# Expert weight preparation on a fixed two-step rhythm instead of a hand-made table

### What is the reference?

```python
def body(acc, p):
    wf1, ws1, hf1, mg1, bb1, wf2, ws2, hf2, mg2, bb2, ge = p
    W1 = wf1 + mg1 * ws1 + hf1
    h = jnp.square(jnp.maximum(flat_x @ W1 + bb1, 0.0))
    W2 = wf2 + mg2 * ws2 + hf2
    y = h @ W2 + bb2
    return (acc + ge[:, None] * y, None)
```

### What does the change do?

All seven dictionaries are replaced by formulas. Expert e now has its fast load in step 2e-1, the accumulation of the up part and both slow loads in step 2e, the accumulation of the down part and the up combination in step 2e+1, and the down combination in step 2e+2. Before, experts 1 to 3 had fast loads in steps 0, 1 and 2 and the later ones one in every third step. The number and the size of all transfers and operations stay the same. The last combination is in step 16 in place of 17, the first in step 1 in place of 0.

```diff
-        FAST_AT = {0: 1, 1: 2, 2: 3, 5: 4, 8: 5, 11: 6, 14: 7}
-        HEBB_UP_AT = {1: 1, 2: 2, 3: 3, 6: 4, 9: 5, 12: 6, 15: 7}
-        HEBB_DOWN_AT = {1: 1, 3: 2, 4: 3, 7: 4, 10: 5, 13: 6, 16: 7}
-        SLOW_UP_AT = {0: 1, 2: 2, 4: 3, 7: 4, 10: 5, 12: 6, 14: 7}
-        SLOW_DOWN_AT = {0: 1, 2: 2, 5: 3, 8: 4, 11: 5, 13: 6, 15: 7}
-        UP_AT = {0: 0, 2: 1, 4: 2, 6: 3, 9: 4, 12: 5, 14: 6, 16: 7}
+        FAST_AT = {2 * e - 1: e for e in range(1, E)}
+        HEBB_UP_AT = {2 * e: e for e in range(1, E)}
+        HEBB_DOWN_AT = {2 * e + 1: e for e in range(1, E)}
+        SLOW_UP_AT = {2 * e: e for e in range(1, E)}
+        SLOW_DOWN_AT = {2 * e: e for e in range(1, E)}
+        UP_AT = {2 * e + 1: e for e in range(E)}
         UP_AT_OF = {e: s for s, e in UP_AT.items()}
-        DOWN_AT = {0: 0, 2: 1, 4: 2, 7: 3, 10: 4, 13: 5, 15: 6, 17: 7}
+        DOWN_AT = {2 * e + 2: e for e in range(E)}
         DOWN_AT_OF = {e: s for s, e in DOWN_AT.items()}
```

### Where does the old version spend its time?

How to read it: one execution, slowest core, us unless ns; L and a number is a source line. 1 busy time by engine, 2 the same in 40 slices (tenths; PEclk the granted TensorE clock), 3 DMA queues, 4 the chain that set the end, 5 groups by cost and what they waited for, 6 DMA issues and landing times.

```text
span 693.2 us, 15146 instructions
## 1 busy us (share of the span) xinstructions
PE 600.5 (87%) x4492; PEld 501.4 (72%) x4493; DVE 415.2 (60%) x1200; ACT 303.1 (44%) x964; POOL 283.5 (41%) x390
## 2 busy tenths in 40 slices
PE   5753469979999997999997999997899999999991
PEld 5753457757676675766775668997799999999980
DVE  6241614645786877888686665656865655555560
ACT  1222104343564564666363445553455455544540
POOL 6030102232227455555635345475553433334332
PEclk9785565575996999999799568998999999999996
DMA  9484677773665565676556441232243222222221
GB/s 221 104 189 126 175 191 128 192 124 72 150 172 128 127 187 115 131 210 129 148 119 171 83 88 51 44 63 43 49 98 59 45 38 45 46 46 40 40 24 18
DMA packets 75769, 73.26 MB, mean 106 GB/s; under 512 B 17002, under 2 KB 64678, under 8 KB 75670
## 3 DMA queue, kind: packets, MB, share of 16 engines
q1 hardware_dynamic: 48664, 51.99, 28.2%
q0 software_dynamic: 25536, 19.66, 18.7%
q10 hardware_dynamic: 1508, 0.87, 0.6%
HBM read 44.72 MB, written 15.95 MB: 88 GB/s over the span
## 4 chain that ended last, share of the span: by engine, by line
PE 33%; DMA 29%; SPq 13%; issue 9%; DVE 6%; POOL 5%; ACT 3%; POOLq 1%; DVEq 0%; ACTq 0%
DMA out_rows<-probs,gate_row 21%; PE pQ L719 5%; PE pQ L841 4%; PE pV L650 3%; PE pS L687 3%; DMA qpack<-mT 3%; DMA experts<-in_L_tok_W 3%; PE pT L599 2%; SPq L473 2%; PE pT L701 2%; SPq L408 2%; PE pS L830 2%; PE pS L825 2%; SPq L441 2%; SPq L526 2%
## 5 line engine op out<-in xcount | busy, mean ns | idle before, releaser
L1014 ACT ACTIVATE probs<-pT 89x356 f32<-89x356 f32 x192 | 88.3, 463 | 151.9 <-PE pT L701 151.6
L1798 POOL DMA_INDIRECT out_rows<-probs,gate_row x52 | 87.0, 1673 | 138.2 <-DMA out_rows<-probs,gate_row 103.1
L1464 DVE TENSOR_REDUCE mx<-pS 89x2 f32<-89x356 f32 x192 | 95.8, 520 | 50.3 <-PE pS L687 48.6
L841 PE MATMUL pQ<-experts,vboth 128*128 x624 | 111.0, 327 | 0.9 <-DVE vboth L1562 0.9
L687 PE MATMUL pS<-kdiag,qpack 96*89 96x356 f32 x192 | 78.3, 412 | 33.9 <-DMA kdiag<-qk_lo 19.9
L841 PEld LDWEIGHTS pQ<-experts,vboth 128*128 128x128 f32 x624 | 100.9, 191 | 1.5 <-issue 1.3
L1558 DVE TENSOR_TENSOR vboth<-stage_s 128x384 f32<-128x384 f32 x104 | 57.8, 559 | 45.7 <-ACT stage_s L1081 45.6
L701 PE MATMUL pT<-qpack,kdiag 98*89 98x178 f32 x384 | 74.4, 289 | 8.5 <-ACT probs L1014 5.6
L1683 POOL DMA_INDIRECT slots<-slot_rows,rowi x64 | 67.5, 1055 | 23.7 <-issue 21.3
L701 PEld LDWEIGHTS pT<-qpack,kdiag 98*89 98x89 f32 x384 | 64.6, 187 | 15.6 <-ACT probs L1014 7.1
L687 PEld LDWEIGHTS pS<-kdiag,qpack 96*89 96x89 f32 x192 | 36.0, 190 | 45.2 <-DMA kdiag<-qk_lo 21.1
(11 more groups left out here) (272 smaller groups left out, 1255.1 us busy)
## 6 DMA issues: line engine op xcount, KB each, us to landing
xs<-slots SPq DMA_DIRECT2D x52, 97.0 KB, 2.0
experts<-in_L_ffn_w_fast SPq DMA_DIRECT2D x8, 576.0 KB
experts<-in_L_ffn_h_fast POOLq DMA_DIRECT2D x8, 576.0 KB, 11.2
stage_s<-in_L_ffn_w_slow SPq DMA_DIRECT2D x8, 576.0 KB, 4.6
qpack<-qk_hi SPq DMA_DIRECT2D x32, 133.5 KB, 3.5
kdiag<-qk_hi SPq DMA_DIRECT2D x64, 66.8 KB, 3.6
experts<-in_L_ffn_w_fast SPq DMA_DIRECT2D x8, 384.0 KB
experts<-in_L_ffn_h_fast POOLq DMA_DIRECT2D x8, 384.0 KB, 5.5
```

Source lines behind the costliest of these rows:

```text
L841: last = mm(pQ[:, 0:C], hid[par][:, k * 128:(k + 1) * 128], experts[:, bass.ds(ew, 1), c0:c0 + C].rearrange("p a w -> p (a w)"), start=(k ...
L1014: sc.activation(probs[:, u % UR].rearrange("p h t -> p (h t)"), pT[u % 2][0:HT, 0:2 * T], ACT.Exp).then_inc(ex_ok[u % UR], 1)
L1464: v.tensor_reduce(mx[:, :, pp, a], pS[u % 2][0:HT, 0:2 * T].rearrange("p (h t) -> p h t", h=2), AX.X, ALU.max).then_inc(mx_ok[u % UR], 1)
L1798: g.indirect_dma_start(out, bass.IndirectOffsetOnAxis(ap=gate_row[r][:, 1:2].bitcast(U32), axis=0), ygate[r % 2], None, compute_op=ALU.add ...
```

### How long did it take before?

| what | before |
|---|---|
| time, median of 3 runs (lowest to highest) | 697.03 us (696.36 to 698.57) |
| the profiled execution's own time | 695.05 us |
| its span in the profile | 693.2 us |
| TensorE busy (share of the span) | 600.5 us (87%) |
| VectorE, ScalarE, GpSimd busy | 415.2, 303.1, 283.5 us |
| mean granted TensorE clock, 95 to 145 us | 0.56 of full |
| the same, 185 to 205 us | 1.00 |
| the same, 205 to 245 us | 0.83 |
| the same, 505 to 690 us | 0.98 |
| share of the DMA engines' time, 95 to 145 us and 505 to 690 us | 0.71 and 0.28 |

### What did the forecast say?

It took GpSimd's in-order wait and issue ahead of the next batch's norm to lengthen steps with an up accumulation. Terms +8 - 8 - 1 - 2 = -3 us gave 694 us, 8 times in 10 between 684 and 708.

### What happened to the run time?

The edit cost 2.1% of the run time.

| | before | after |
|---|---|---|
| median of 22 runs each (lowest to highest) | 696.26 us (684.54 to 701.10) | 709.89 us (698.66 to 720.13) |
| ratio to the kernel before, 95% interval | | 1.0206 (1.0155 to 1.0257) |
| the profiled execution's own time | 695.05 us | 698.37 us |
| its span | 693.2 us | 696.5 us |

The kernel became about 2% slower. Each ratio in this document compares undisturbed runs alone, so it can differ a little from the quotient of the two medians. The profiled execution of after was one of its fastest; the first experiment profiles the same kernel again in an execution of 716.66 us, and the readings rest on both.

A forecast was written before the change was run, and what follows sets the result against it.

The forecast's parts named there:

- -9 us at the start of the attention steps: Steps 0 to 3: fewer accumulations and loads save 8 us in steps 1 to 3 and 1 us in step 0.
- +8 us in steps 4 to 15: Steps 4 to 15: two up and one down accumulation move in, 239.1 us in place of 230.9.
- -2 us at their end: Last attention step: rid of an accumulation's last step and two combinations', about 2 us less.
- a pair of steps priced from the old table: Steps 4 to 15: six pairs, up step 21.1 us plus down step 18.8 us, make 239.1 us.
- the reason given for a long step with an up accumulation: GpSimd, in order, waits for the maxima's copy (74.3 us in 6 waits), issues transfers, then computes the next batch's norm.
- premise that the clock starts low whatever the table is: Steps 1 to 3: low starting clock keeps them at 64 us, not 57.2, a gain of 8 us.
- The way to the other side that was named: Clock dips in every pair, 1 us more per twelve steps; steps 1 to 3 gain only 3: +14, 711 us; slower 0.37.

The follow-up runs named there:

- the first experiment: The changed kernel run again unaltered, as the measure for the next three experiments: 711.17 us, ratio to the kernel before 1.0203 (1.0121 to 1.0285).

### Why was the prediction wrong?

The prediction was 694 us, from -9 us at the start of the attention steps, +8 us in steps 4 to 15 and -2 us at their end, with a range of 684 to 708 us. The kernel took 709.89 us where the one before took 696.26 us, a ratio of 1.0206 (1.0155 to 1.0257).

**The main cause: the up combination now waits for its accumulation.** The h weights of an expert are added by two DMAs, which with the new two-step rhythm need 17 to 20 us from GpSimd's issue until both parts are in. VectorE then adds the slow weights (the combination) one step later, and reaches that place after about 14 us (issue at 246.6 us, VectorE ready at 260.5, released at 264.6 in one instance). VectorE works in order, and behind the combination stand the residual, two norms and the low part of the next batch's input, so the whole attention pipeline waits. The wait came to 29.5 us in seven places in a profiled execution of 716.66 us, and to 23.6 us in six in one of 698.37 us; the kernel before has none. With the same transfers in the same steps, but the accumulation landing in a tile that the combination does not need (this kernel leaves the h weights out of the up weights), it took 689.51 us, 0.9896 (0.9805 to 0.9988) of the kernel before. With only VectorE's order changed, the combination at the end of its step, it took 699.99 us, 1.0051 (0.9994 to 1.0108); with the combination one step later 702.37 us, 1.0003 (0.9932 to 1.0073).

The Trainium skill, "PSUM — Partial Sum Buffer", Engine vs sequencer instructions, says that the queues of ScalarE, VectorE and GpSimd are strictly first in, first out. The trace agrees: the residual's addition started at 265.58 us, behind the combination that was released at 264.57 us.

**The step that failed: a pair of steps priced from the old table.** The prediction took 21.1 us for a step with an up accumulation and 18.8 us for one with a down accumulation from the kernel before, and made six pairs, 239.1 us for steps 4 to 15. In the old table five of seven experts had two or three steps between accumulation and combination, and for the two with one step (leads of 15.6 and 14.5 us) the accumulation had landed in time, its last part 13.0 and 13.2 us after its issue. So no wait was in the price. The sum counted who issues a transfer and when, and not when it lands against when it is needed. Steps 4 to 15 measured 255.3 us in the faster profiled execution and 266.9 us in the slower one; without the dependence they took 246.1 us, 7 us over the prediction. A pair, 39.9 us in the prediction, took 45.2 to 45.9 us in the slower execution from step 6 to step 13, and 40.2 to 41.7 us without the dependence. The order inside a pair was wrong too: with the rhythm the steps with an up accumulation took 17.8 to 18.4 us in the slower execution, the steps with the combination about 27. And the reason given for a long step with an up accumulation, GpSimd's 74.3 us of waits for the copy of the maxima in the kernel before, lay mostly elsewhere: 61.9 us of it fell into steps 1 to 3.

| profiled execution | up to step 1 | steps 1 to 3 | steps 4 to 15 | from step 16 on | span |
|---|---|---|---|---|---|
| before, 695.05 us | 95.5 | 72.1 | 230.9 | 294.7 | 693.2 |
| after, 698.37 us | 91.2 | 61.6 | 255.3 | 288.4 | 696.5 |
| after, 716.66 us | 91.0 | 61.6 | 266.9 | 295.3 | 714.8 |
| after, accumulation into another tile, 692.53 us | 91.3 | 58.2 | 246.1 | 295.1 | 690.7 |

**What held, and what was luck.** The sign at the start held: the prediction gave 1 us up to step 1 and 8 us in steps 1 to 3, and 4.4 and 10.5 us were gained. Its premise that the clock starts low whatever the table is did not: the granted clock was 0.89 and 1.00 in steps 1 and 2 of the changed kernel, 0.56 and 0.50 in the kernel before. Fewer loads stand in these steps; that they alone raised the clock was not tested. The whole sum is close to a rhythm without a new wait, -3 us predicted and -2.5 us between the spans of the first and the last row of the table, but that is luck: 18.2 us were gained ahead of step 4, where 9 were predicted, and 15.2 us lost in steps 4 to 15, where 8 were. The 2 us expected at the end did not show steadily: the part from step 16 on was 6.3 us shorter in one execution of after and 0.6 us longer in the other.

**The way to the other side that was named** had the right time, 711 us, but not the main cause, so the agreement is luck. It held that, with no step free of an accumulation, the granted clock would dip in every pair. It does dip: over steps 7 and 9 it was 0.61 and 0.65 of full, and 0.71 in both with the wait taken away, against 0.94 to 1.00 in step 8 between them. TensorE was idle for 4.1 us of step 9 with the wait and for 1.3 us without it. But the kernel without the dependence too has an accumulation in nearly every step, and as a whole it was not slower than the kernel before, so the dips alone do not make the loss. They may make part of the 15.2 us by which its steps 4 to 15 are longer than before; no run separated that.

**What else fell.** The loss is not the combination's own work, about 1.8 us, of which its first part (1.02 us) stands ahead of the residual and the norm: it stayed there in the run with the other tile, and moving it to the end of the step in the kernel before made that one slower, 706.66 us, 1.0229 (1.0164 to 1.0294). It is not crowded transfers as such: all bytes moved in their steps where the loss was gone. With fast loads and accumulations one step earlier the wait for the accumulation vanished, but the kernel took 737.96 us, 1.0612 (1.0522 to 1.0702): one expert's slow and the next one's fast loads now shared a step, and VectorE waited 60.0 us for the token rows behind them, 19.1 us in the changed kernel.

**What stays open: why the landing got longer.** The second part of an up accumulation landed 14.2 us after its issue in the kernel before (median), 18.0 us in the instance above of the changed kernel, and 14.0 us (median) in the kernel with the earlier accumulations, where no slow load stands in their step. This growth of about 4 us is as large as a wait. Slow loads in the same step may be what causes it, but no run moved them alone.

### What carries over to other kernels?

When a schedule is changed, write for each transfer its issue, its landing and its first use, and compare the lead with the landing time measured in the trace; a price per step taken from the old schedule holds only while every lead stays longer than its landing. The landing time is no constant either: with the new schedule it grew from about 14 to 18 us here. On an engine that works in order, a wait of some us costs what stands behind it, so an operation that is not urgent and may have to wait belongs behind the urgent ones or a step later. A fix that moves a transfer earlier has to look at who stands behind it in its new place.

### What did the runs show of the hardware that was not expected?

Two accumulating DMAs of 384 and 192 KB, issued together by GpSimd, were 17 to 20 us on their way in the changed kernel, at a DMA share of 0.52 to 0.78 in steps 4 to 14. The wait matched the whole price: taking away waits of 3.84 and 4.04 us shortened those steps by 3.5 and 4.5 us. It did not come as idle time alone: 2.7 of the 3.5 us and 1.7 of the 4.5 us were busy time of TensorE, whose granted clock rose from 0.61 and 0.65 to 0.71 when the wait was gone.
